# Cross outputs of the second head pair in runs of 224 columns, six probability slots, another pair order, front and tail

**Profile.** One profiled execution on the slowest core, in us unless ns is written; L12 is line 12 of the kernel. 1 busy time (PEld: TensorE's weight loads), 2 busy tenths in 40 slices (PEclk: granted clock), 3 DMA queues, 4 the chain that ended last, 5 costly groups with the idle time before them and its releaser, 6 DMA issues.

```text
span 167.5 us, 3076 instructions; the slowest of 8 cores (166.4 to 167.6 us)
## 1 busy us (share of the span) xinstructions
PE 159.9 (95%) x1116; PEld 131.8 (79%) x1116; DVE 112.7 (67%) x237; ACT 113.3 (68%) x200; POOL 73.2 (44%) x78
## 2 busy tenths in 40 slices
PE   7599989999999999999999999999999999989991
PEld 7598979977899998877779987888886784656660
DVE  0348999999822599878261769766873690889831
ACT  3438497093367739799945795779869277899930
POOL 1580804973169842600011659996204107127500
PEclk9999999999999999999999999999999999999998
DMA  5899959849999999998798976999990000200003
GB/s 129 220 274 333 323 183 308 311 159 280 282 336 327 243 290 308 342 335 300 206 272 112 303 276 181 256 342 267 289 327 24 0 6 18 110 0 0 0 13 100
DMA packets 10815, 35.12 MB, mean 210 GB/s; under 512 B 1720, under 2 KB 2240, under 8 KB 10688
## 3 DMA queue, kind: packets, MB, share of 16 engines
q1 hardware_dynamic: 10768, 34.93, 68.9%
q10 hardware_dynamic: 32, 0.00, 0.0%
HBM read 34.43 MB, written 0.47 MB: 208 GB/s over the span
## 4 chain that ended last, share of the span: by engine, by line
PE 81%; ACT 7%; DVE 5%; DMA 3%; issue 1%; POOL 1%; POOLq 0%
PE psum L73 13%; PE psum L74 12%; PE psum L75 12%; PE psum L1366 7%; PE psum L1353 7%; PE psum L1332 4%; PE psum L1310 4%; PE psum L1393 4%; DMA first<-in_front 3%; PE psum L1336 3%; ACT w_q L686 3%; PE psum L1479 3%; PE psum L1221 2%; PE psum L1460 2%; PE psum L1211 2%; ACT h_g L775 2%
## 5 line engine op out<-in xcount | busy, mean ns | idle before, releaser
L632 ACT ACTIVATE w_hi<-w_raw 128x1024 fp32r<-128x1024 f32 (+1 forms) x18 | 18.4, 1036 | 9.2 <-DMA w_raw<-in_w_split 9.2
L825 DVE TENSOR_TENSOR w_lo<-w_raw,w_hi 128x1024 fp32r<-128x1024 f32 x16 | 21.1, 1335 | 1.3 <-ACT w_hi L632 1.3
L962 DVE TENSOR_REDUCE small<-psum 112x1 f32<-112x750 f32 x16 | 14.9, 938 | 7.7 <-PE psum L1336 7.7
L727 ACT ACTIVATE prob<-psum,small 112x750 f32<-112x750 f32 x16 | 14.1, 885 | 6.5 <-DVE small L962 6.4
L73 PE MATMUL psum<-xt_hi,w_hi 128*128 128x224 f32 x64 | 17.9, 279 | 0.6 <-DVE xt_lo L836 0.6
L74 PE MATMUL psum<-xt_lo,w_hi 128*128 128x224 f32 x64 | 17.6, 275 | 0.0
L75 PE MATMUL psum<-xt_hi,w_lo 128*128 128x224 f32 x64 | 17.5, 274 | 0.0
L566 POOL TENSOR_SCALAR f_raw<-f_raw,wq_inv 128x1024 f32<-128x1024 f32 x12 | 13.3, 1120 | 9.2 <-DVE o_f L996 5.2
L682 ACT ACTIVATE f_raw<-f_raw 128x1024 f32<-128x1024 f32 x16 | 16.7, 1047 | 0.1
L686 ACT ACTIVATE w_q<-f_raw,magic 128x1024 bf16<-128x1024 f32 x12 | 13.6, 1145 | 0.0
L1353 PE MATMUL psum<-idn,prob 112*125 112x112 f32 x96 | 13.2, 273 | 0.1
(11 more groups left out here) (184 smaller groups left out, 427.2 us busy)
## 6 DMA issues: line engine op xcount, KB each, us to landing
f_raw<-in_w_ffn SPq DMA_DIRECT2D x28, 512.0 KB, 9.0
w_raw<-in_w_split SPq DMA_DIRECT2D x19, 512.0 KB, 8.8
w_raw<-in_w_ffn SPq DMA_DIRECT2D x4, 512.0 KB, 7.7
tab<-in_xpos SPq DMA_DIRECT2D x2, 896.0 KB, 11.8
first<-in_front SPq DMA_DIRECT2D x3, 444.0 KB, 6.2
dmat<-pw_scr SPq DMA_DIRECT2D x1, 1127.0 KB, 10.6
wq_f<-in_w_split SPq DMA_DIRECT2D x2, 512.0 KB, 12.6
ctx_raw<-in_ctx_t SPq DMA_DIRECT2D x1, 561.0 KB, 10.1
```

What stands on the lines that cost most here:

```text
L632: act.activation(flat(w_hi, n), flat(w_raw, n), ACT.Copy).then_inc(w_hi_done, 1)
L727: act.activation(prob[:, u % PROB_SLOTS, :], score_row(u), ACT.Exp, bias=negmax[:, t, h:h + 1], accum_out=rsum[:, t, h:h + 1]).then_inc(ex ...
L825: dve.tensor_tensor(flat(w_lo, n), flat(w_raw, n), raw(flat(w_hi, n)), ALU.subtract).then_inc(w_lo_dve, 1)
L962: dve.tensor_reduce(negmax[:, t, h:h + 1], score_row(u), AX.X, ALU.max, negate=True).then_inc(max_done, 1)
```

**Starting point.**

| | us |
|---|---|
| device time, median of 3 runs (lowest to highest) | 190.26 (168.99 to 190.39) |
| the profiled execution's own time | 169.39 |
| its span, slowest core | 167.5 |
| TensorE matmuls busy in it | 159.9 (95%) |
| VectorE busy | 112.7 (67%) |
| ScalarE busy | 113.3 (68%) |
| GpSimd busy | 73.2 (44%) |
| TensorE's share of the chain that ended last | 81% |

**Computes.**

```python
x = x + _L0_attn_ref(_layernorm(x, axis=-1), w_qkv, w_gated, w_proj, decay)   # retention, 8 heads, gated
x = x + _L0_xattn_ref(_layernorm(x, axis=-1), ctx_768, Wq, Wk, Wv, Wo, bo)
x = x + _L0_ffn_ref(_layernorm(x, axis=-1), w1, b1, w2, b2, gamma, beta)      # quantised weights and activations

def _L0_xattn_ref(x, context, Wq, Wk, Wv, Wo, bo):
    q = (x @ Wq).reshape(B, Nq, HEADS, DIM_HEAD)
    k = (context @ Wk).reshape(B, context.shape[1], HEADS, DIM_HEAD)
    v = (context @ Wv).reshape(B, context.shape[1], HEADS, DIM_HEAD)
    sim = jnp.einsum('bihd,bjhd->bhij', q, k) * SCALE
    attn = jax.nn.softmax(sim, axis=-1)
    out = jnp.einsum('bhij,bjhd->bihd', attn, v)
    return out.reshape(B, Nq, HEADS * DIM_HEAD) @ Wo + bo
```

**Change tried.**

- GROUPS, the order of (head pair, tile), becomes (0,0) (1,0) (1,1) (2,0) (3,0) (0,1) (2,1) (3,1). The outputs of groups 1 and 2, head pair 1 of both tiles, are made by one run of matmuls whose moving operand has both tiles' 112 columns, taken from two probability slots, and are copied out at once.
- Probability slots go from 4 to 6; the buffer cout moves to another group of the same memory region.
- In the rounds of units 6 to 13 two units' scores are followed by two units' transposes, and then by both halves of one group's outputs. The round of units 6 and 7 has no outputs.
- Front: chunk 0's context and its two blocks of key weights are loaded apart, the second context half in three loads, with the tokens' load after the first of them. TensorE does the two products with high weights for four key blocks, then the four with low weights. 11 warm-up products instead of 13. ScalarE and VectorE have another order there.
- Tail: the last product of the second tile's cross projection goes ahead of the first tile's turning; one clock-holding product instead of two; a row copy goes between the halves of an activation rounding.

```diff
@@ -61,7 +61,7 @@
...
 LO_ON_POOL = (13, 15)
-PT_SLOTS, PROB_SLOTS = 4, 3
+PT_SLOTS, PROB_SLOTS = 6, 3
 SPLIT = [n for n, p in enumerate(PIECES) if p[0] not in ("wk", "wq", "wo")]
@@ -254,7 +255,10 @@
...
         Y_BANK, YT_BANK = (0, 2), (1, 3)
-        GROUPS = [(0, 0), (1, 0), (2, 0), (0, 1), (3, 0), (1, 1), (2, 1), (3, 1)]
+        GROUPS = [(0, 0), (1, 0), (1, 1), (2, 0), (3, 0), (0, 1), (2, 1), (3, 1)]
+        MERGED = 1
+        FIRST_PAIR = [GROUPS.index((c, t)) for c, t in ((0, 0), (1, 1))]
+        OUT_COLS = [slice(0, TT), slice(TT, 3 * TT), None, slice(0, TT), slice(TT, 2 * TT), slice(0, TT), slice(TT, 2 * TT), slice(0, TT)]
         UNITS = [(2 * c + j, t) for c, t in GROUPS for j in range(2)]
@@ -383,16 +387,16 @@
...
 
-        def pt_free(g):
-
-            return o_full, g + 1
+        def outputs_made(g):
+
+            return o_full, g + 1 if g <= MERGED else g
 
...
                 return on_f, 2 * t + 2
-            return o_copied, sum(a < KC - 1 for a, _ in GROUPS[:g + 1])
+            return o_copied, sum(a < KC - 1 for n, (a, _) in enumerate(GROUPS[:g + 1]) if n != MERGED + 1)
 
@@ -405,10 +409,16 @@
...
 
-            for c in range(CC):
+            sp.dma_start(first[:, 0, 0:KW], front[:, 0, 0:KW]).then_inc(c_in[0], 16)
+            for n in range(2):
+                part = slice(KW + n * 256, KW + (n + 1) * 256)
+                sp.dma_start(first[:, 0, part], front[:, 0, part]).then_inc(k_in[n], 16)
+            for c in range(1, CC):
                 sp.dma_start(first[:, c, :], front[:, c, :]).then_inc(c_in[c], 16)
-            sp.dma_start(ctx_raw[:, :, K_HALF[1]], ctx_t).then_inc(c_in[CC], 16)
+            sp.dma_start(ctx_raw[:, 0, K_HALF[1]], ctx_t[:, 0, :]).then_inc(c_in[CC], 16)
             sp.dma_start(x_in_b[:, :, :], x_rows).then_inc(x_in, 16)
+            for c in range(1, CC):
+                sp.dma_start(ctx_raw[:, c, K_HALF[1]], ctx_t[:, c, :]).then_inc(c_in[CC + c], 16)
             sp.dma_start(idn[:, :], ident).then_inc(const_in, 16)
@@ -631,6 +641,10 @@
...
 
+            def k_weight_0(n):
+                act.wait_ge(k_in[n], 16)
+                act.activation(w_hi[:, n, 0:256], first_keys[:, 0, n, :], ACT.Copy).then_inc(w_hi_done, 1)
+
             def k_weight(c):
@@ -698,8 +712,8 @@
...
             table(ACT.Silu)
-            in_order((c_split, 0), (k_weight, 0), (c_split, 1), (k_weight, 1), (c_split, 2), (k_weight, 2),
-                     (c_split, 3), (k_split, 0), (k_split, 1), (c_split, 4), (c_split, 5), (k_split, 2), (k_split, 3), (w, 2), (k_split, 4), (k_split, 5))
+            in_order((c_split, 0), (k_weight_0, 0), (k_weight_0, 1), (k_weight, 1), (c_split, 1), (k_weight, 2), (c_split, 2),
+                     (c_split, 3), (c_split, 4), (k_split, 0), (c_split, 5), (k_split, 1), (k_split, 2), (k_split, 3), (w, 2), (k_split, 4), (k_split, 5))
             x_split()
@@ -738,8 +752,9 @@
...
                 c, t = GROUPS[g]
-                act.wait_ge(o_full, g + 1)
-                act.activation(o_f[:, c, t * TT:(t + 1) * TT], P[:, O_BANK, (g % 2) * TT:(g % 2 + 1) * TT], ACT.Copy).then_inc(o_copied, 1)
+                act.wait_ge(*outputs_made(g))
+                tile = slice(0, T) if g == MERGED else slice(t * TT, (t + 1) * TT)
+                act.activation(o_f[:, c, tile], P[:, O_BANK, OUT_COLS[g]], ACT.Copy).then_inc(o_copied, 1)
 
@@ -748,15 +763,16 @@
...
             in_order((y_copy, 1), (f, 13), (q_split, 0), (f, 14), (exp, 0), (exp, 1), (q_split, 1), (f, 15), (exp, 2), (bv_copy, NST - 1),
-                     (exp, 3), (exp, 4), (f_sign, 0), (pt_copy, 3), (exp, 5), (o_copy, 0), (exp, 6), (f_sign, 1),
-                     (pt_copy, 5), (exp, 7), (o_copy, 1), (exp, 8), (f_sign, 2), (pt_copy, 7), (exp, 9), (o_copy, 2), (f_sign, 3), (exp, 10), (f_sign, 4),
-                     (pt_copy, 9), (exp, 11), (o_copy, 3), (exp, 12), (pt_copy, 11), (r_copy, 0), (exp, 13), (f_sign, 5),
+                     (exp, 3), (exp, 4), (f_sign, 0), (pt_copy, 3), (exp, 5), (o_copy, 0),
+                     (exp, 6), (exp, 7), (pt_copy, 5), (f_sign, 1), (exp, 8), (exp, 9), (pt_copy, 7), (f_sign, 2), (o_copy, 1),
+                     (exp, 10), (exp, 11), (pt_copy, 9), (f_sign, 3), (o_copy, 3), (exp, 12), (exp, 13), (pt_copy, 11), (r_copy, 0), (f_sign, 4), (f_sign, 5),
                      (pt_copy, 12), (exp, 14), (f_sign, 6), (f_sign, 7), (pt_copy, 13), (o_copy, 5), (exp, 15), (x2_copy, 0), (pt_copy, 14), (pt_copy, 15), (o_copy, 6), (r_copy, 1))
...
 
-            def x_quant(t):
-                act.wait_ge(f_xt_full, t + 1)
-                for part in (slice(0, KC // 2), slice(KC // 2, KC)):
+            def x_quant(t, halves=(0, 1)):
+                for half in halves:
+                    part = slice(half * KC // 2, (half + 1) * KC // 2)
+                    act.wait_ge(f_xt_full, t + 1)
                     act.activation(xq_t[:, part, t * TT:(t + 1) * TT], P[:, 6 + t, 0:KC * TT].rearrange("p (c n) -> p c n", c=KC)[:, part, :], ACT.Identity, bias=magic[:, 1:2]).then_inc(f_xt, 1)
@@ -786,8 +802,9 @@
...
             f_sign(8)
-            x_quant(0)
+            x_quant(0, (0,))
             r_row(0)
+            x_quant(0, (1,))
             f_sign(9)
@@ -824,9 +841,13 @@
...
 
+            def k_weight_0(n):
+                dve.wait_ge(w_hi_done, n + 1)
+                dve.tensor_tensor(w_lo[:, n, 0:256], first_keys[:, 0, n, :], raw(w_hi[:, n, 0:256]), ALU.subtract).then_inc(w_lo_dve, 1)
+
             def k_weight(c):
                 part = slice(c * 256, (c + 1) * 256)
-                dve.wait_ge(w_hi_done, c + 1)
+                dve.wait_ge(w_hi_done, c + 2)
                 dve.tensor_tensor(w_lo[:, 0:2, part], first_keys[:, c, :, :], raw(w_hi[:, 0:2, part]), ALU.subtract).then_inc(w_lo_dve, 1)
@@ -904,21 +925,20 @@
...
             w = w_split_lo
-            in_order((c_split, 0), (k_weight, 0), (c_split, 1), (k_weight, 1), (c_split, 2), (k_weight, 2),
-                     (c_split, 3), (k_split, 0), (k_split, 1))
+            in_order((c_split, 0), (k_weight_0, 0), (k_weight_0, 1), (c_split, 1), (k_weight, 1), (c_split, 2), (k_weight, 2), (c_split, 3))
 
...
                 dve.bn_stats(ln_st[:, t, :], x_in_b[:, t, :]).then_inc(ln_stats, 1)
-                c_split(CC + 1 + t)
             for t in range(NT):
...
                 dve.bn_aggr(ln_mv[:, t, :], ln_st[:, t, :]).then_inc(ln_var, 1)
-            in_order((k_split, 2), (k_split, 3))
+            in_order((c_split, 4), (k_split, 0), (c_split, 5))
             dve.wait_ge(ln_rstd, 1)
...
                 dve.tensor_scalar(xn[:, t, :], x_in_b[:, t, :], ln_mv[:, t, 0:1], ln_rs[:, t:t + 1], ALU.subtract, ALU.mult).then_inc(xn_done, 1)
+            in_order((k_split, 1), (k_split, 2), (k_split, 3))
             in_order((w, 2), (k_split, 4), (k_split, 5))
@@ -961,11 +981,13 @@
...
 
-            def pt_copy(u):
-                for half in range(1 if u in COPY_ON_ACT else 2):
+            def pt_copy(u, halves=(0, 1)):
+                for half in halves:
+                    if half == 1 and u in COPY_ON_ACT:
+                        continue
                     dve.wait_ge(pt_full, 2 * u + half + 1)
                     if u >= PT_SLOTS:
-                        dve.wait_ge(*pt_free((u - PT_SLOTS) // 2))
+                        dve.wait_ge(*outputs_made((u - PT_SLOTS) // 2))
                     dve.tensor_copy(pt[:, u % PT_SLOTS, half, :], P[:ST, pt_bank(u, half), 0:3 * TT]).then_inc(pt_dve, 1)
@@ -997,8 +1019,8 @@
...
                 g, tile = GROUPS.index((KC - 1, t)), slice(t * TT, (t + 1) * TT)
-                dve.wait_ge(o_full, g + 1)
-                dve.tensor_tensor(o_f[:, KC - 1, tile], P[:, O_BANK, (g % 2) * TT:(g % 2 + 1) * TT], r_b[:, KC - 1, tile], ALU.mult).then_inc(on_f, 1)
+                dve.wait_ge(*outputs_made(g))
+                dve.tensor_tensor(o_f[:, KC - 1, tile], P[:, O_BANK, OUT_COLS[g]], r_b[:, KC - 1, tile], ALU.mult).then_inc(on_f, 1)
 
@@ -1010,13 +1032,21 @@
...
             pt_copy(2)
-            for u in range(3, 12):
-                row_max(u + 2)
-                pt_copy(u)
-                if u == 3:
-                    f_mean(1)
-                if u == 9:
+            row_max(5)
+            pt_copy(3)
+            f_mean(1)
+            for g in range(3, 7):
+                row_max(2 * g)
+                if g < 6:
+                    pt_copy(2 * g - 2, (0,))
+                    row_max(2 * g + 1)
+                    pt_copy(2 * g - 2, (1,))
+                else:
+                    pt_copy(2 * g - 2)
+                    row_max(2 * g + 1)
+                if g == 5:
                     sums_inverse(0)
+                pt_copy(2 * g - 1)
             on_norm(0)
@@ -1138,7 +1168,7 @@
...
             pe.wait_ge(init, 3)
-            for _ in range(13):
+            for _ in range(11):
                 pe.matmul(P[:, 0, 0:128], ones[:, :], ones[:, :], start=True, stop=True)
@@ -1149,11 +1179,24 @@
...
 
```

(79 more changed lines are left out.)

**Outcome.** The kernel now needs 1.7% more time.

The changed kernel is slower. Its device time is 172.13 us (median of 6 runs, 171.42 to 190.96), and the ratio to the kernel before is 1.0166 with a 95% interval of 1.0116 to 1.0216. Both kernels had executions near 190 us, in which the cores of one die ran at a lower clock; the ratio leaves them out. Put beside the kernel before a second time, the same changed kernel came to 1.0163 (1.0109 to 1.0218), so about 2.8 us are lost against a forecast of 0.5 us gained. The first ratio rests on two executions of the kernel before (168.99 and 169.08 us), the second on 17 (169.27 to 171.15 us).

A forecast was written before the change was run, and what follows sets the result against it. TensorE was taken to bound the kernel where the change acts. Gains of 0.6 + 0.34 + 0.2 less 0.6 us of waiting gave 0.5 us off 168.99 us, so 168.4 us, range 166.8 to 169.8.

The forecast's parts named there:

- The merged outputs save 0.34 us: Cross attention outputs: 48 matmuls at 61 ns become 24 of 224 columns at about 108 ns, 0.34 us saved.
- The round without outputs costs 0.6 us: Cross attention, scores 6 and 7: maximum and exponential end after TensorE is ready for scores 9, about 0.6 us new waiting.
- The other rounds cost nothing: Cross attention, paired rounds that have outputs: the forecast sum held no term for new waiting there.
- the strongest way to a slower kernel: Cross attention: VectorE waits four times 0.9 us, second tile's queries 1 us late; 173.5 us without front gain.
- late queries of the second tile: Cross attention: the second tile's queries, now wanted at unit 4, would come late by 1 us.
- The regrouped projection is neutral: Tail: the regrouped projection was to neither gain nor lose time.
- One clock-holding product less saves 0.2 us: Tail: one clock-holding product fewer saves half of 0.45 us, entered in the sum as 0.2 us.
- The front gains 0.6 us: Front: smaller loads and high products first start the keys over 1 us sooner, of which 0.6 us was let through.
- the step that I named as a reason for caution: Front: the token path through VectorE has key splits behind it, one reason to let only 0.6 us through.

**Why the prediction was wrong.**

I forecast 168.4 us, 0.5 us less than the fastest run before; the kernel takes about 2.8 us more (ratio 1.0166, again 1.0163). The main cause is the order of work on TensorE in the cross attention and the tail: the new orders take away the work that covered the answers of the slower engines. The two stages lose 0.77 and 0.53 us, 1.3 us together, on every core of every run that has them. With the old cross attention alone put back the kernel took 171.03 us beside 172.43 us of the changed one (ratios 1.0056 and 1.0163, intervals apart). With one product of the tail put back it took 171.77 us (1.0112); that interval overlaps, but the tail was 0.84 us shorter in every core. The front adds 0.5 to 0.9 us in the mean of the cores.

- **The merged outputs save 0.34 us.** Measured are 0.50 us: 24 matmuls of 224 columns take 2.42 us where four halves of 12 matmuls took 4 x 0.73 us. The direction was right, but the reason was not, so that the size came near is luck. I took the saving from matmuls of twice the columns. But two halves of 112 columns that follow each other already save 0.16 us (1.30 us for 24 matmuls), and three such joints make 0.48 of the 0.50 us. Inside a run a matmul of 112 columns took 48 ns and one of 224 columns 95 ns; my 61 ns were a half's whole time over its twelve matmuls, with the change from and to other work in it. The Trainium skill, "TensorE: Matmul & The Clock Gate", section "Wait — 56ns, not 53.3ns?", puts the start-to-start time of matmuls at full clock at the columns over 2.4 GHz plus about 2.5 ns. By that rule, an estimate of 49 and 96 ns, merging saves only the small fixed part of each matmul, and the trace agrees.
- **The round without outputs costs 0.6 us.** Right: TensorE waits 0.48 us before scores 9 by the profile, and from start to start the two units' scores of that round took 0.74 us more than the next pair.
- **The other rounds cost nothing.** This is the step of the cross attention that failed. I looked at the round with the least work and took the others for covered. In the last one, of units 12 and 13, two units' transposes follow each other, and the second needs a bank of the first, which is free only after two copies on VectorE: 0.78 us of waiting by the profile, 1.0 us from start to start. With one half of the outputs moved between the two transposes, all but 0.05 us of that wait was gone and the stage took 33.59 instead of 34.16 us. In each of the three paired rounds before it the transposes lost another 0.2 us to a copy. All delays come to 2.4 us; 0.8 us less for the outputs and 0.8 us less for changes between kinds of work make the 0.77 us lost. What I had named as the strongest way to a slower kernel, a wait for VectorE in every paired round, was right in kind, with 0.2 us three times and 1.0 us once in place of four times 0.9 us; the other part of it, late queries of the second tile, did not occur (10.46 to 10.48 us from the first scores to those of unit 5, as before).
- **The regrouped projection is neutral.** This is the step of the tail that failed. Before, the last product of 0.86 us ran between the turning of the activations and the first feed-forward product, while ScalarE rounded them. The change runs it first, and TensorE then waits 0.53 us by the profile, 0.70 us from start to start. With the product put back behind the turning the tail was 0.84 us shorter. That I counted TensorE's work, and not what it covers, is the same error as in the rounds above.
- **One clock-holding product less saves 0.2 us.** In line with the runs: the feed-forward stage is 0.17 us shorter, and 0.31 us with the product put back. No run changed this alone.
- **The front gains 0.6 us.** It lost 0.5 to 0.9 us in the mean of the cores. The keys do start sooner, and smaller loads are no loss: their first product came at 5.2 to 5.9 us instead of 6.1 to 8.2 us, and with the loads whole again the front ended at 50.51 instead of 49.8 us. But the step that I named as a reason for caution, key splits behind the tokens on VectorE, cost about 0.7 us. In every core the tokens were turned 2.62 us after they were normalised, instead of 0.2 us, since TensorE's products of a key block stood between and waited for a split. With the splits ahead of the normalisation, seven cores ended the front at 49.21 us, as before (49.28), against 49.9 us. So this step failed twice: the sooner start of the keys gained nothing at the front's end even then, and the later token path cost more than I allowed for it.

How much of the 2.8 us is the change is less sure than its sign. The kernel before was run again beside the experiments. The 19 of these 41 executions in which a core had a mean granted clock of 0.985 to 0.990 took 170.5 to 171.4 us, the other 22 took 169.0 to 170.1 us. The two executions behind the first ratio are both of the second kind. The cores at 0.995 or more have a mean span of 166.9 us in these 41 executions and of 168.7 us in the nine of the changed kernel: 1.8 us, close to what the stages give (1.3 us and 0.5 to 0.9 us of the front). The stages place 2.3 to 2.6 us in the latest core. The kernel before with the new front alone came to a ratio of 1.001, the changed kernel with the old front to 1.0052, and together that is less than the whole. But both stand beside a set in which 13 of 24 executions of the kernel before had such a core, and the second result of the whole beside one in which 6 of 17 had. So the 1.3 us of the two stages are shown, and what of the rest is the front and what is the spread from execution to execution stays open.

**What to carry to other kernels.**

An instruction on the bounding engine does two things: it takes its time, and it covers the answer of another engine. Before work is gathered into longer runs, list for each place it leaves what was being waited for there, and for how long; here uncovered waits of 2.4 us outweighed 1.6 us of savings in the cross attention, and one product moved by one place cost 0.84 us. Ask it of every round, and of the last round of a loop above all, where banks and buffers are assigned in another way than inside it. And measure waits from start to start against a round that waits for nothing: the profile's idle time showed 1.26 of the 2.4 us.

**What was not expected of the hardware.**

In both profiled executions of the changed kernel one core of the eight ran TensorE at half clock for a while in the front. The busy time of TensorE and its granted clock in stretches of core 1 of the changed kernel (columns: stretch, length, busy time with instructions, clock, DMA share, GB/s):

```profile
5.00:10.00 5.00, 2.77 (x16) 1.00 0.98 253
10.00:15.00 5.00, 4.40 (x16) 0.66 1.02 290
15.00:20.00 5.00, 5.00 (x31) 1.00 1.03 347
```

A mean of 0.66 over five microseconds fits a stretch at 1.2 GHz and the rest at 2.4 GHz, and there key products of 376 columns followed each other at 0.31 us, while at full clock it was 0.17 us. Ahead of it TensorE had been busy for 2.77 of 5 us, and by the end of a stretch with 4.40 of 5 us busy the clock was full again. The Trainium skill, "TensorE: Matmul & The Clock Gate", section "What's actually happening", says that the clock is held at 1.2 GHz by default and that activity releases it; the trace agrees with that in kind. Such a stretch stands in five of the profiled executions with the new front (both of the changed kernel, and those with the key splits ahead of the normalisation, with the old cross attention, and with outputs moved between two transposes), and in none of the kernel before or with the old front. Those cores ended their front at 50.5 to 51.4 us and were mostly among the latest. But it is not shown that the new front brings it. In the profiled executions exactly the cores with such a stretch have a mean granted clock of 0.985 to 0.990, and all others 0.995 or more. By that mark 19 of 41 executions of the kernel before in the later comparisons had such a core, 3 of 10 of the changed kernel with the old front, and 5 of 9 of the changed kernel. In the kernel before it went with about 1.5 us of device time (medians 171.13 and 169.61 us); where in the span it lay there, no trace shows. Not tried was a run that alters only this, by more warm-up products for instance, so its share of the 2.8 us stays open.

The profile's naming of a releaser is an inference. For the transposes of unit 11 it named an exponential that ended 0.03 us after a copy. By the code only the copy can have been waited for, and the starts agree: they follow the copy's end by 0.145 to 0.147 us in all eight cores.
